# Ten shared tiles ahead of the sorted blocks of a mixture-of-experts decoder layer, its sends dealt out and its first sort begun one cross step sooner

## The diff under test

1. The feed-forward order becomes: shared tiles 0 to 9 (`FRONT`), 43 sorted blocks, 35 sorted blocks, shared tiles 10 to 31. For tiles 0 to 9 the shared part is added before the routed one and kept in a separate tile (`first_total` for tile 0), tiles 10 to 17 as before, and for tiles 18 to 31 the shared part also comes first.
2. The sends of the first part, still one per tile and choice, go out as 4, 3, 7, 3, 7, 3 around the norms of the steps 13 to 15; the remaining 9 stand behind the last norm, 7 of them ahead of the last `y_scale` and 2 behind it.
3. The sort of the first part is cut into smaller stages: the sigmoid and the largest gate go into step 11, the rest into other places of the steps 12 and 13.
4. The gathers, statistics and final normalisations get new places (`ROUTED_AT`, `STATS_AT`, `X3_AT`), and `z_scale` works on groups of 10, 8, 5, 5, 3 and 1 tiles in place of seven of 4, one of 2 and two of 1.

The core of the diff; the splitting of `largest` and `best_expert` into smaller functions with the same instructions is left out:

```diff
-COUNTED = 17
+COUNTED = 13
...
-def send_rows(nc, h, act, t):
+def send_rows(nc, h, act, t, k):
     at = t - h["tiles"].start
-    for k in range(2):
-        nc.gpsimd.indirect_dma_start(h["x"], bass.IndirectOffsetOnAxis(h["pos"][:, k, at:at + 1], 0),
-                                     act[:, t, :], None).then_inc(h["sent"], 16)
+    nc.gpsimd.indirect_dma_start(h["x"], bass.IndirectOffsetOnAxis(h["pos"][:, k, at:at + 1], 0),
+                                 act[:, t, :], None).then_inc(h["sent"], 16)
...
-    N = sum(BLOCKS) + PAIRS
-    SHARED = sum(BLOCKS)
-    LAST = [range(4 * n, 4 * n + 4) for n in range(7)] + [range(28, 30), range(30, 31), range(31, 32)]
-    LAST_AT = [11, 17, 22, 28, 30, 31, 32, 34, 35, 36]
+    ROUTED = sum(BLOCKS)
+    N = ROUTED + PAIRS
+    LAST = [range(0, FRONT), range(FRONT, SPLIT[0]), range(18, 23), range(23, 28), range(28, 31), range(31, 32)]
+    first_total = m["first_total"]
+    ROUTED_AT = [FRONT + BLOCKS[0] + 8 + (8 * t + 4) // 5 for t in range(SPLIT[0])]
+    ROUTED_AT += [ROUTED + max(FRONT + 6 + (9 * u + 4) // 5, SPLIT[0] + 2 + u) for u in range(SPLIT[1])]
+    STATS_AT = [ROUTED_AT[t] + 1 for t in range(FRONT)] + [ROUTED + t + 3 for t in range(FRONT, SPLIT[0])]
+    for t in range(SPLIT[0], PAIRS):
+        STATS_AT.append(max(ROUTED_AT[t] + 1, STATS_AT[-1]))
+    X3_AT = [FRONT + ROUTED + 2 + t for t in range(FRONT)] + [FRONT + ROUTED + 14 + t for t in range(SPLIT[0] - FRONT)]
+    X3_AT += [FRONT + ROUTED + 23 + t for t in range(5)] + [ROUTED_AT[31] + 1] * 5 + [ROUTED_AT[31] + 3] * 4
+
+    def shared(n):
+        if n < FRONT:
+            return n
+        return n - ROUTED if n >= FRONT + ROUTED else None
+
+    def summed(t):
+        return total[:, t, :] if t else first_total[:, :]
...
     def source(n):
-        if n >= SHARED:
-            return act[:, n - SHARED, :]
+        if shared(n) is not None:
+            return act[:, shared(n), :]
...
             def body(i):
...
                     logits(i - 3, bank("x2", 0))
+                if i == FIRST_SORT:
+                    sort(0, best_expert)
+                if i == FIRST_SORT + 1:
+                    sort(0, expert_blocks)
+                if i == FIRST_SORT + 2:
+                    sort(0, block_experts)
                 if i >= 1:
                     values_low(i - 1, 0, bank)
                     values_low(i - 1, 1, bank)
                 keys(i, 3)
                 if i >= 2:
                     x2(i - 2)
+                if i == FIRST_SORT - 1:
+                    dve.wait_ge(halves[0]["l_exp"], 1)
+                    sort(0, best_gate)
                 if i == FIRST_SORT:
-                    dve.wait_ge(halves[0]["l_exp"], 1)
-                    sort(0, best_expert, second_expert)
+                    sort(0, second_expert, count_tokens)
                 if i == FIRST_SORT + 1:
-                    sort(0, expert_blocks, positions)
+                    sort(0, positions)
                 softmax_in(i, 0)
...
                 softmax_in(i, 1)
                 if i == FIRST_SORT:
-                    sort(0, gate_values, count_tokens)
-                if i == FIRST_SORT + 1:
-                    sort(0, block_experts)
+                    sort(0, own_rank, gate_values)
...
             def take(n):
                 dve.wait_ge(f["down"], n + 1)
-                if n < SHARED:
+                if shared(n) is None:
                     nc.vector.tensor_copy(source(n), ps_z[:, 0:D]).then_inc(f["y"], 1)
                 else:
-                    t = n - SHARED
-                    dve.wait_ge(f["sum"], t + 1)
-                    nc.vector.scalar_tensor_tensor(out=total[:, t, :], in0=ps_z[:, 0:D], scalar=1.0 / 3.0,
-                                                   in1=total[:, t, :], op0=ALU.mult, op1=ALU.add).then_inc(f["y"], 1)
+                    t = shared(n)
+                    if FRONT <= t < SPLIT[0]:
+                        dve.wait_ge(f["sum"], t + 1)
+                    nc.vector.scalar_tensor_tensor(out=summed(t), in0=ps_z[:, 0:D], scalar=1.0 / 3.0,
+                                                   in1=total[:, t, :] if FRONT <= t < SPLIT[0] else act[:, t, :],
+                                                   op0=ALU.mult, op1=ALU.add).then_inc(f["y"], 1)
...
-                if i == FIRST_SORT:
-                    exp_logits(halves[0])
...
+                if i == FIRST_SORT - 1:
+                    exp_logits(halves[0])
...
-            def send(half, tiles):
-                for t in tiles:
-                    send_rows(nc, halves[half], act, t)
+            def send(half, lo, hi):
+                for n in range(lo, hi):
+                    send_rows(nc, halves[half], act, sum(SPLIT[:half]) + n // 2, n % 2)
...
                 if i > FIRST_SORT:
-                    per = -(-SPLIT[0] // (STEPS - 1 - FIRST_SORT))
-                    now, to_send = to_send[:per], to_send[per:]
-                    send(0, now)
+                    send(0, SENDS[2 * (i - FIRST_SORT) - 2], SENDS[2 * (i - FIRST_SORT) - 1])
                 norm(i, 0)
+                if i > FIRST_SORT:
+                    send(0, SENDS[2 * (i - FIRST_SORT) - 1], SENDS[2 * (i - FIRST_SORT)])
             norm(STEPS - 1, 1)
             y_scale(14)
+            send(0, SENDS[-1], SENDS[-1] + 7)
             y_scale(15)
+            send(0, SENDS[-1] + 7, 2 * SPLIT[0])
...
             for t in range(SPLIT[0]):
                 bring_back(0, t)
+            z_scale(0)
             pool.wait_ge(halves[1]["y_out"], 16 * len(CHUNKS[1]))
-            for n in range(len(LAST)):
-                for t in range(3 * n + min(n, 1), min(3 * n + 4, SPLIT[1])):
-                    bring_back(1, t)
-                z_scale(n)
+            for t in range(SPLIT[1]):
+                bring_back(1, t)
+                if t in (6, 9, 12):
+                    z_scale((6, 9, 12).index(t) + 1)
+            z_scale(4)
+            z_scale(5)
...
 FIRST_SORT = SPLIT[0] // 2 + 3
+SENDS = (0, 4, 7, 14, 17, 24, 27)
+FRONT = 10
```

More of the change, by code:

```diff
@@ L436, in routing_half, with sigmoid, source_of, largest_gate @@
     return h
[L439 to L444, removed]
+def sigmoid(nc, then, r, h):
+    gate = flat(r["gate"][:, h["tiles"], :])
+    then(nc.vector.tensor_scalar(gate, gate, 1.0, None, ALU.add))
+    then(nc.vector.reciprocal(gate, gate))
+def source_of(r, h, k):
+    return r["rest"][:, 0:h["size"], :] if k else r["gate"][:, h["tiles"], :]
+def largest_gate(nc, then, r, h, k):
+    then(nc.vector.tensor_reduce(h["best"][:, k, :], source_of(r, h, k), AX.X, ALU.max))
+def first_of_largest(nc, then, r, h, k):
+    n, chosen = h["size"], h["pick" if k else "sel"]
+    then(nc.vector.tensor_tensor(chosen[:, :, :], source_of(r, h, k), over_keys(h["best"][:, k, :], E), ALU.is_equal))
     then(nc.vector.tensor_tensor_scan(flat(r["count"][:, 0:n, :]), flat(r["keep"][:, 0:n, :]), flat(chosen[:, :, :]), 0.0,
@@ L449, in largest, with without_best @@
                                         in1=flat(chosen[:, :, :]), op0=ALU.is_equal, op1=ALU.mult))
[L452 to L460, removed]
+def without_best(nc, then, r, h):
     rest = r["rest"][:, 0:h["size"], :]
@@ L464, in second_expert, with best_gate, best_expert @@
                                         in1=flat(r["gate"][:, h["tiles"], :]), op0=ALU.mult, op1=ALU.add))
-    largest(nc, then, r, h, 1, rest, h["pick"])
+def best_gate(nc, then, r, h):
+    sigmoid(nc, then, r, h)
+    largest_gate(nc, then, r, h, 0)
+def best_expert(nc, then, r, h):
+    first_of_largest(nc, then, r, h, 0)
+def second_expert(nc, then, r, h):
+    without_best(nc, then, r, h)
+    largest_gate(nc, then, r, h, 1)
+    first_of_largest(nc, then, r, h, 1)
 def gate_values(nc, then, r, h):
@@ L483, in count_tokens, with own_rank @@
                                       ALU.mult, ALU.add))
+def own_rank(nc, then, r, h):
     then(nc.vector.tensor_tensor(h["rank"][:, :, :], h["upto"][:, :, :], h["chosen"][:, :, :], ALU.subtract))
@@ L762, in lasting_memory @@
     m.update({"z_stats": sb("ff_z_stats", [P, PAIRS, 6]), "z_moments": sb("ff_z_moments", [P, PAIRS, 2]),
-              "z_rstd": sb("ff_z_rstd", [P, PAIRS])})
+              "z_rstd": sb("ff_z_rstd", [P, PAIRS]), "first_total": sb("ff_first_total", [P, D])})
     return m
@@ L863, in where @@
     def where(n):
-        half, b = (0, n) if n < BLOCKS[0] else (1, n - BLOCKS[0])
+        half, b = (0, n - FRONT) if n < FRONT + BLOCKS[0] else (1, n - FRONT - BLOCKS[0])
         c = [hi > b for _, hi in CHUNKS[half]].index(True)
@@ L888, in keep @@
                 lo, hi = CHUNKS[half][c]
-                sp.wait_ge(f["y"], BLOCKS[0] * half + hi)
+                sp.wait_ge(f["y"], FRONT + BLOCKS[0] * half + hi)
                 sp.dma_start(sorted_rows(halves[half]["y"], lo, hi), rows[half][c][:, :, :]).then_inc(halves[half]["y_out"], 16)
@@ L1361, in routed @@
                 at = t - h["tiles"].start
+                if t < FRONT:
```

(51 more changed lines are left out.)

## What the kernel has to compute

```python
x = _layernorm(x + _L0_attn_ref(x, Wqkv, Wout))
x = _layernorm(x + _L0_xattn_ref(x, ctx, ctx, Wq, bq, Wk, bk, Wv, bv, Wu, bu))
x = _layernorm(x + _L0_ffn_ref(x, Wg, Ws1, Ws3, Ws2, We1, We3, We2))

def _L0_ffn_ref(x, Wg, Ws1, Ws3, Ws2, We1, We3, We2):
    gates = jax.nn.sigmoid(xf @ Wg)
    vals, idx = jax.lax.top_k(gates, 2)
    vals = vals / vals.sum(axis=-1, keepdims=True)
    w = jnp.zeros((T, E), x.dtype).at[jnp.arange(T)[:, None], idx].add(vals)
    shared = jax.nn.silu(xf @ Ws1) * (xf @ Ws3) @ Ws2
    h = jax.nn.silu(jnp.einsum('td,edf->tef', xf, We1)) * jnp.einsum('td,edf->tef', xf, We3)
    routed = jnp.einsum('tef,efd,te->td', h, We2, w)
    out = (shared + routed) / 3
```

## Where the time went without the edit

| | before |
|---|---|
| median of three runs | 716.22 us (715.72 to 717.61) |
| the profiled execution, its span | 716.27 us, 714.5 us |
| busy: TensorE, VectorE, ScalarE, GpSimd | 91%, 75%, 58%, 45% |
| chain that ended last | TensorE 69%, VectorE 16%, GpSimd 6% (the sends, L537, 5%) |
| TensorE idle, 375 to 395 us (a plain step) | 0.1 of 20 us |
| TensorE idle, 433 to 455 us and 477 to 496 us | 7.1 of 22 us, 8.4 of 19 us |

### Its profile

How to read it: one execution, slowest core, us unless ns; L and a number is a source line. 1 busy time by engine, 2 the same in 40 slices (tenths; PEclk the granted TensorE clock), 3 DMA queues, 4 the chain that set the end, 5 groups by cost and what they waited for, 6 DMA issues and landing times.

```text
span 714.5 us, 25721 instructions
## 1 busy us (share of the span) xinstructions
PE 651.0 (91%) x10344; PEld 553.7 (77%) x10344; DVE 535.3 (75%) x1391; ACT 412.6 (58%) x974; POOL 323.3 (45%) x338
## 2 busy tenths in 40 slices
PE   6999999988999999999999885985989999999992
PEld 3777777777899899999999775974757777778771
DVE  7899999966787788888788886663575444687895
ACT  3677776644666666666666453553555555556651
POOL 4457666426333333322222127674006706743781
PEclk9999999999999999999999997997999999999997
DMA  8322220003100000000000001115002273322222
GB/s 265 85 65 56 58 65 24 4 2 97 41 25 24 17 25 24 10 9 11 10 9 11 11 6 41 39 35 163 17 27 75 82 196 86 85 69 61 63 67 74
DMA packets 52162, 38.10 MB, mean 53 GB/s; under 512 B 4048, under 2 KB 48592, under 8 KB 52048
## 3 DMA queue, kind: packets, MB, share of 16 engines
q1 hardware_dynamic: 47952, 28.07, 13.7%
q0 software_dynamic: 4096, 8.40, 4.0%
HBM read 19.94 MB, written 16.52 MB: 51 GB/s over the span
## 4 chain that ended last, share of the span: by engine, by line
PE 69%; DVE 16%; POOL 6%; issue 4%; ACT 3%; DMA 1%; POOLq 0%; ACTq 0%; DVEq 0%
PE banks L1119 5%; POOL x_sorted L537 5%; PE banks L170 4%; PE banks L962 4%; PE banks L989 4%; PE banks L226 4%; PE banks L963 3%; PE banks L964 3%; PE banks L999 3%; PE banks L147 3%; PE banks L1121 3%; PE banks L1010 3%; PE banks L1120 3%; DVE ff_hidden L1345 2%; PE banks L1140 2%
## 5 line engine op out<-in xcount | busy, mean ns | idle before, releaser
L1608 POOL TENSOR_TENSOR ca_prob<-ca_prob,ca_rsum 128x1024 f32<-128x1024 f32 x32 | 60.9, 1905 | 169.9 <-DVE ca_rsum L1247 169.8
L1345 DVE TENSOR_TENSOR ff_hidden<-ff_gated,banks 128x256 f32<-128x256 f32 x110 | 46.0, 419 | 60.8 <-ACT ff_gated L1546 59.9
L322 POOL TENSOR_TENSOR sa_prob<-sa_logit,sa_top 128x512 f32<-128x512 f32 x64 | 65.4, 1043 | 57.6 <-DVE sa_top L270 54.6
L1632 POOL DMA_INDIRECT ff_back<-y_sorted,rt_pos x64 | 61.6, 962 | 53.8 <-DMA y_sorted<-ff_rows 35.4
L537 POOL DMA_INDIRECT x_sorted<-act,rt_pos x64 | 61.9, 967 | 45.8 <-DVE rt_pos L521 27.1
L962 PE MATMUL banks<-ca_t_hi,ca_wqk 128*128 128x256 f32 x256 | 77.9, 304 | 3.8 <-issue 2.0
L1546 ACT ACTIVATE ff_gated<-banks 128x256 f32<-128x256 f32 x110 | 42.2, 384 | 54.6 <-PE banks L1121 54.4
L963 PE MATMUL banks<-ca_t_hi,ca_wqk 128*128 128x256 f32 x256 | 73.5, 287 | 0.0
L964 PE MATMUL banks<-ca_t_lo,ca_wqk 128*128 128x256 f32 x256 | 73.5, 287 | 0.0
L1483 ACT ACTIVATE ca_o<-banks 128x512 fp32r<-128x512 f32 x64 | 34.8, 596 | 51.5 <-PE banks L1010 51.5
L1235 DVE TENSOR_REDUCE ca_top<-banks 128x8 f32<-128x512 f32 x64 | 41.0, 682 | 26.6 <-PE banks L989 26.6
(11 more groups left out here) (210 smaller groups left out, 1968.9 us busy)
## 6 DMA issues: line engine op xcount, KB each, us to landing
x_sorted<-zeros SPq DMA_DIRECT2D x9, 512.0 KB, 3.3
ff_rows<-x_sorted SPq DMA_DIRECT2D x8, 512.0 KB, 6.9
y_sorted<-ff_rows SPq DMA_DIRECT2D x8, 512.0 KB, 4.4
ca_cn<-in_ctx SPq DMA_DIRECT2D x16, 128.0 KB, 2.2
ca_w_raw<-in_L_ffn_We SPq DMA_DIRECT2D x16, 128.0 KB, 2.2
out<-ff_total SPq DMA_DIRECT2D x7, 256.0 KB
w<-in_L_ffn_We SPq DMA_DIRECT2D x2, 512.0 KB, 5.0
x_sorted<-act,rt_pos POOLq DMA_INDIRECT x64, 2.2
```

What stands on the lines that cost most here:

```text
L322: nc.gpsimd.tensor_tensor(heads(prob[:, i % 2, part]), heads(logit[:, i % 2, part]), over_keys(top[:, i % 2, hs]), ALU.subtract).then_inc( ...
L1345: nc.vector.tensor_tensor(hidden[:, n % 2, :], gated[:, n % 2, :], ps_u[n % 2][:, FF:2 * FF], ALU.mult).then_inc(f["mul"], 1)
L1608: nc.gpsimd.tensor_tensor(heads(prob[:, p, :]), heads(prob[:, p, :]), over_keys(rsum[:, p, :]), ALU.mult).then_inc(s["norm"], 1)
L1632: nc.gpsimd.indirect_dma_start(back[half][:, kth, t, :], None, h["y"], bass.IndirectOffsetOnAxis(h["pos"][:, kth, t:t + 1], 0)).then_inc(h ...
```

## Expected

The prediction took TensorE to bound the cross-attention steps, with GpSimd stopping it where the change acts. Minus 23, plus 5 and plus 8.5 made about minus 9.5 us, a forecast of 706.7 us, range 701 to 712.

## Measured

Change in run time: -1.4%.

The changed kernel takes 707.4 us (median of four runs, 705.31 to 710.11) against 716.43 us for the kernel before, run beside it; the medians differ by 9.0 us. The ratio of the two kernels, taken over the runs, is 0.9857 with a 95% interval of 0.9831 to 0.9882, which would be 10.2 us. Either way the gain is under 2% and clear of the noise. The profiled execution took 710.11 us, with a span of 708.4 us.

A forecast was written before the change was run, and what follows sets the result against it.

The forecast's parts named there:

- 23 of the 27 us of the last four cross steps come back: Last four cross-attention steps: 27 us lost against plain steps, 23 taken back by dealt sends and early shared tiles.
- Two sends behind the last y scale put the first rows about 9 us later, a wait of 5 us: After the last norm: two sends, landing and loading delay the first sorted rows, so TensorE waits an estimated 5 us.
- Ten tiles moved ahead push the gathers' start by 16.5 us: Behind the last sorted block: ten tiles fewer cover the gathers, at most 1.7 us each, start 16.5 us later.
- Behind the gathers' start the tail needs about 46 us, 8 less than before: Kernel's end: 28 gathers, three scalings, landing and last normalisation need about 46 us; with the later gathers, net plus 8.5.
- The sum: Whole kernel: minus 23, plus 5, plus 8.5, about minus 9.5 us.
- The case for slower: Whole kernel: half the loss kept, first rows 9 us late, gathers 10 us over lost tiles: about 721 us, chance 0.06.

## Looking back

### Why the prediction was right

The main cause of the 9.0 us: the last four cross-attention steps get 24.3 us shorter. Of these, 18.6 us come from dealing GpSimd's sends into its idle time together with shared tiles that TensorE can take while the rows are still under way, and 5.7 us from better places for the sort on VectorE. Then 15.3 us come back: the tiles moved ahead stand before the gathers and no longer beside them, and the first rows still come late.

- *23 of the 27 us of the last four cross steps come back.* Right: 24.3 us (104.4 to 80.1 us; four plain steps are 77.4). With the sort alone put back to its old places they took 85.8 us, so 5.7 us are the sort and 18.6 us the dealt sends together with the tiles in front.
- *Two sends behind the last y scale put the first rows about 9 us later, a wait of 5 us.* Right in kind, too small. The last y scale (GpSimd's scaling for the normalisation behind the last cross-attention step), the two sends behind it, their landing and the load took 9.4 us, and the rows came 27.9 us behind the last norm, near the 28.5 of the forecast (19.5 to the scaling and about 9). But TensorE asked for them at 21.6 us, and not at 23.5 (the 28.5 less the wait of 5), and so waited 6.3 us. Behind the wait it ran for 5.2 us at 1.2 GHz, which the sum left out. With the two sends moved ahead of that scaling the second part's gathers started 8.0 us sooner: 6.3 us for the wait, 0.8 us between the first sorted block and the gathers, and 0.9 us by which that execution was ahead before the wait, with a higher granted clock around the last norm. That kernel took 700.1 us, a ratio of 0.9753 to the kernel before instead of 0.9857.
- *Ten tiles moved ahead push the gathers' start by 16.5 us.* Too large. With the wait of 5 us it was to be 21.5 us from the last norm, and it was 22.1 (156.7 to 178.8), but this agreement is in part luck. With the two sends moved up and no wait left, the tiles alone pushed the gathers by 14.1 us (156.7 to 170.8), or 15.0 without that execution's 0.9 us. The price was high: it spread the tail over 32 tiles, but five of them had begun before the gathers did (the first at 645.1, the gathers at 652.9 us), and a tile there mostly took 1.5 to 1.6 us, not 1.7.
- *Behind the gathers' start the tail needs about 46 us, 8 less than before.* Right within 1 us: 47.0 instead of 53.8 us. The gathers and scalings on GpSimd now set the end; TensorE is done 15 us earlier. In all five kernels with tiles in front this tail is 45.9 to 47.0 us, whether ten or fourteen stand there.
- *The sum* was minus 23 for the steps, plus 5 for the wait, plus 8.5 for tiles and tail. The traces have minus 24.3, plus 8.0, plus 7.3 (14.1 less 6.8), which is minus 9.0 us. The terms were off by 1 to 3 us and nearly cancel, so the mechanism was right and the closeness of the sum is partly luck.
- *The case for slower* (half of the loss kept, first rows 9 us late, gathers 10 us longer than the tiles they lost) did not come: 2.7 us of the 27 were kept and the tail was as short as forecast.

What the forecast did not say outright is that dealt sends and tiles in front pay only together. With the tiles in front and the new sort, but sends twelve at a time, the kernel was as fast as before (717.1 us, ratio 0.9988, interval 0.9972 to 1.0004): the norms again waited behind the sends, 12.6 us on TensorE. With the sends dealt and no tiles in front it was too (717.8 us, ratio 1.0, 0.9977 to 1.0024): the norms were free, and TensorE waited 19.9 us in one piece for the first rows. The 36 sends take 1.26 us each on GpSimd, 45 us in all, from the moment when the positions are known; dealing them only moves who waits, until there is work that needs neither the norms nor the rows. The new places of the sort were run only with tiles in front: beside sends twelve at a time they made no faster kernel, and beside dealt sends they gave 4.0 us by the traces, 5.4 us by the ratios.

And an idle TensorE was not in itself lost time. With fourteen tiles in front its 6.3 us wait was filled, and the kernel took as long as with ten (ratio 0.9873, 0.9842 to 0.9903). The end is set by when the 78 sorted blocks are done and the 28 gathers can start, and the four tiles did not move that: 178.4 us behind the last norm instead of 178.8.

### What to carry to other kernels

Where an engine both issues transfers and computes in one queue, count its idle stretches and deal the issues into them; then look at once for what waits for the last issue, and give the engine that waits work which needs none of them. Work moved ahead to fill such a hole is taken from somewhere: if it covered a chain of gathers at the end, price that chain alone, since it sets the end from then on. Where a wait lies on the chain that sets the end, shorten the chain ahead of it (two sends ahead of a scaling gave about 7 us) rather than fill the wait with work from elsewhere (four more tiles gave nothing).

### What the runs showed of the hardware

- An indirect send or gather of 128 rows holds GpSimd for 0.94 to 0.98 us as a rule, the first of a group for 1.0 to 1.3 us, and the next follows 0.30 us later, dealt out or in a row alike. From issue to landing the sends took 2.3 us (median of 36 in the changed kernel, 2.2 before):

```profile
x_sorted<-act,rt_pos POOLq DMA_INDIRECT x36, 2.3
```

  The Trainium skill ("DMA: Bandwidth & Descriptors", Anatomy of one DMA — SWDGE (gpsimd) path) has a fit of 2.0 us plus the bytes at 436 GB/s, an estimate of 2.2 us for the 64 KB of a send by that page; the trace agrees.
- Behind a wait of 6.3 us TensorE ran for 5.2 us at a granted clock of 0.50. From the first sorted block to the second it took 3.7 us instead of 1.9, but the lower clock cost only about 0.8 us up to the gathers, by the kernel in which the wait was gone and the clock stayed at 1.00.
- The granted clock differed between profiled executions in places where the kernels do the same work. Behind the turn from self- to cross-attention it was 0.55 in one and 0.78 in another, and the first came out 2.3 us later; around the last norm it was 0.66 in one (the changed kernel) and 1.00 in another (the two sends moved up), and the first came out 0.9 us later. Why it fell more deeply in one of them was not looked into.
